# Expert outputs scattered to (choice, token) rows by GpSimd, with a shorter router lag, moved PE fillers and late sums on VectorE

### What is the reference?

```python
# 1: a recurrence over 128 steps, all 16 sequences side by side
for t in range(128):
    r = decay * r + kt * vt                      # k = v = ctx
    inp = (qt * r) @ Wi.T + bi                   # q = layernorm(x)
    gate = sigmoid(inp @ Wg.T + bg)
    state = tanh((gate * state + (1 - gate) * inp) @ A.T + inp @ Bm.T)
    out[t] = state @ Wo.T + bo
# 2: 24 experts, each token goes to its two best ones
xn = layernorm(x); scores = xn @ gate_w + gate_b
topk_val, topk_idx = top_k(scores, 2); gates = softmax(topk_val)
y_e = gelu(xn @ w1[e] + b1[e]) @ w2[e] + b2[e]   # 128 -> 512 -> 128
x = x + xn + sum over the two choices of gate * y_e
# 3: attention over ctx per sequence, with a mask by length, then tanh(concat(query, c) @ W_out.T + b_out)
# 4: RMS norm, attention between the 16 heads of each token, then 8 dense experts mixed by a softmax
```

### What was edited?

Recurrence and router: `BEHIND` goes from 4 to 3, and the projection, the statistics, the norm, the scores, the ranks and the scatter of a tile move to earlier steps. There are 24 fillers before the loop, one in each lead-in step, two per step in the last two tiles and for 16 steps behind the last one, none in steps 0 and 1 of the tiles between, and 14 before the first expert. The products of the context with Win move into the loop. The zero fills are shared by SyncE (experts 0 to 5), ScalarE (6 to 14) and GpSimd (15 to 23).

Experts: each scattered row has one more word, the row of (choice, token) where its output goes; ScalarE makes the second copy of the rows. VectorE takes the larger of that word and the tile's own row (so a zero row goes to a dump), and GpSimd scatters the output tile by it; there are four output buffers instead of two, and the loop of SyncE is written out. The sums that found the gather rows fall away.

Last stage: each half of the (choice, token) rows is loaded by four plain DMAs, from SyncE and from ScalarE, once all stores have landed. Two sums of the last three sequences (`LATE`) move from GpSimd to VectorE.

```diff
-ZERO_AT = (0, 4, 8, 12, 18, 24)
+ZERO_AT = (0, 6, 15, 24)
+Y_AT = (0, 2, 6, 11, 16)
+YG = [g for g in range(4) for _ in range(Y_AT[g], Y_AT[g + 1])]
+LW = D + 1
 ZG = len(ZERO_AT) - 1
-AHEAD, BEHIND = 3, 4
+AHEAD, BEHIND = 3, 3
 
 
...
-        lists = nc.dram_tensor("lists", (NE * CAP, D), F32, kind="Internal").ap()
-        said = nc.dram_tensor("said", (NT * P, D), F32, kind="Internal").ap()
+        lists = nc.dram_tensor("lists", (NE * CAP, LW), F32, kind="Internal").ap()
+        said = nc.dram_tensor("said", (NT * P + 2 * TOK, D), F32, kind="Internal").ap()
         res_dram = nc.dram_tensor("res_dram", (TOK, D), F32, kind="Internal").ap()
-        route_dram = nc.dram_tensor("route_dram", (4, TOK), F32, kind="Internal").ap()
+        route_dram = nc.dram_tensor("route_dram", (2, TOK), F32, kind="Internal").ap()
         rows_dram = nc.dram_tensor("rows_dram", (3, NROW), BF16, kind="Internal").ap()
...
-        xin, xsT, yS = tiles_a[:, 0:4, :], tiles_a[:, 4:6, :], tiles_a[:, 6:8, :]
+        xin = sb("xin", [P, 4, LW])
+        rows_y = sb("rows_y", [P, 8], I32)
+        own_row = sb("own_row", [P, NT], I32)
+        xsT, yS = tiles_a[:, 4:6, :], tiles_a[:, 0:4, :]
...
+        def load_y(eng, k):
+
+            y = said[NT * P + k * TOK:NT * P + (k + 1) * TOK, :].rearrange("(t b) d -> t b d", b=B)
+            for g in range(4):
+                some = slice(Y_AT[g], Y_AT[g + 1])
+                eng.dma_start(yg[k][:, some, :], y[:, some, :]).then_inc(ld_y[g], 16)
...
             sp.wait_ge(tab_ok, 1)
+            row = [sp.value_load(tab[1:2, j:j + 1], min_val=0, max_val=NE * CAP - P) for j in range(4)]
+            sp.wait_ge(st_zero[0], 16 * (ZERO_AT[1] - ZERO_AT[0]))
             sp.wait_ge(scattered, 16 * 2 * TILES)
+            for j in range(NT):
+                u = j % 4
+                if j >= 4:
+                    row[u] = sp.value_load(tab[1:2, j:j + 1], min_val=0, max_val=NE * CAP - P)
+                    sp.wait_ge(p_in, j - 3)
+                    sp.wait_ge(rows_ok, j - 3)
+                for zg in range(1, ZG):
+                    if j == ZERO_AT[zg]:
+                        sp.wait_ge(st_zero[zg], 16 * (ZERO_AT[zg + 1] - ZERO_AT[zg]))
+                sp.dma_start(xin[:, u, :], lists[bass.ds(row[u], P), :]).then_inc(ld_in[u], 16)
+
+            for u in range(4):
+                sp.wait_ge(st_y[u], 16 * ((NT - u + 3) // 4))
+            load_y(sp, 0)
...
+            for tile_, step, n, base in ((xn_row[:, :, D:LW].rearrange("p i a -> p (i a)").bitcast(I32), P, TILES, NT * P),
+                                         (xn_row2[:, :, D:LW].rearrange("p i a -> p (i a)").bitcast(I32), P, TILES, NT * P + TOK),
+                                         (own_row[:], P, NT, 0)):
+                g.iota(tile_, pattern=[[step, n]], base=base, channel_multiplier=1,
+                       allow_small_or_imprecise_dtypes=True).then_inc(k_iota, 1)
...
+                if (i := tile(j - 3)) is not None:
+
+                    pool.wait_ge(slot_ok, i + 1)
+                    if i == 0:
+                        pool.wait_ge(k_iota, 7)
+                    for k, source in enumerate((xn_row, xn_row2)):
+                        if k == 1:
+                            pool.wait_ge(row2_ok, i + 1)
+                        pool.indirect_dma_start(lists[:, :], bass.IndirectOffsetOnAxis(ap=sloti[:, k, i:i + 1], axis=0),
+                                                source[:, i, :], None).then_inc(scattered, 16)
...
+            pool.wait_ge(endrow_ok, 1)
+            zero_fill(pool, 2)
...
-                if (i := tile(j - 4)) is not None:
-
-                    pool.wait_ge(slot_ok, i + 1)
-                    for k in range(2):
-                        pool.indirect_dma_start(lists[:, :], bass.IndirectOffsetOnAxis(ap=sloti[:, k, i:i + 1], axis=0),
-                                                xn[:, i, :], None).then_inc(scattered, 16)
+            pool.wait_ge(endrow_ok, 1)
...
-            for zg in range(1, ZG):
-                zero_fill(pool, zg)
...
-            for i in range(0, B + 13):
-                if (t := seq(i)) is not None:
-                    p = t % 2
-                    ge(pool, d_x2, t - 1)
-                    pool.indirect_dma_start(yg[1][:, p, :], None, said[:, :],
-                                             bass.IndirectOffsetOnAxis(ap=rowD[:, 1, t:t + 1], axis=0)).then_inc(gathered[p], 16)
...
+            for j in range(NT + 4):
+                if j >= 4:
+                    o = j - 4
+                    pool.wait_ge(s_y, o + 1)
+                    pool.wait_ge(rows_ok, o + 1)
+                    pool.indirect_dma_start(said[:, :], bass.IndirectOffsetOnAxis(ap=rows_y[:, o % 8:o % 8 + 1], axis=0),
+                                            yS[:, o % 4, :], None).then_inc(st_y[o % 4], 16)
...
+                if (t := seq(i - 11)) is not None and t < LATE:
...
+                if (t := seq(i - 10)) is not None and t < LATE:
...
+                if k == 1 and (i := tile(j - 2)) is not None:
+                    act.wait_ge(ln2_x, i + 1)
+                    s.activation(xn_row2[:, i, 0:D], xn[:, i, :], ACT.Copy).then_inc(row2_ok, 1)
...
+                if k == 5 and (b := tile(j - 1)) is not None:
+                    act.wait_ge(p_kw, b + 1)
+                    s.activation(ctxT[:, tcol(b)], bank[4][:, P:2 * P], ACT.Copy, scale=-1.0).then_inc(s_kw, 1)
...
-            for k, at_ in enumerate((0, 1, 3, 5)):
-                act.wait_ge(p_kw, k + 1)
-                s.activation(ctxT[:, g512(k)], bank[at_][:], ACT.Copy, scale=-1.0).then_inc(s_kw, 1)
-
+            act.wait_ge(endrow_ok, 1)
+            zero_fill(act, 1)
...
+            s.activation(ready[:], rmse[:], ACT.Gelu)
...
+            for u in range(4):
+                act.wait_ge(st_y[u], 16 * ((NT - u + 3) // 4))
+            load_y(act, 1)
...
-            def keep_warm():
-
-                mm(bank[7][:].rearrange("p (r n) -> p r n", r=4), onesb[:], lower[:].unsqueeze(1).to_broadcast([P, 4, P]))
+            def keep_warm(n=1):
+
+                for _ in range(n):
+                    mm(bank[7][:].rearrange("p (r n) -> p r n", r=4), onesb[:], lower[:].unsqueeze(1).to_broadcast([P, 4, P]))
 
             pe.wait_ge(k_shaped, 2)
+            pe.wait_ge(gs_ok, 1)
+            keep_warm(24)
             pe.wait_ge(k_dve, 2)
             for n in range(FIRST, STOP):
                 j, k = divmod(n, STEPS)
+                if n < 0:
+                    keep_warm()
                 if 0 <= n < T:
 
                     pe.wait_ge(gs_ok, n + 1)
                     mm(bank[j % 2][:, k * B:(k + 1) * B], W("AT"), gs[:, n % 2, :], start=False, stop=False).then_inc(u_ok, 1)
-                    keep_warm()
+                    if j >= TILES - 2 and k > 1:
+                        keep_warm(2)
+                    elif j < 2 or k > 1:
+                        keep_warm()
+                if T <= n < T + 2 * STEPS:
+                    keep_warm(2)
                 if k == 0 and (m := tile(j + 1)) is not None:
...
+                if k == 4 and (b := tile(j - 1)) is not None:
+                    pe.wait_ge(x1_ok, b + 1)
+                    mm(bank[4][:, P:2 * P], W("Win"), ctxT[:, tcol(b)]).then_inc(p_kw, 1)
...
-            for c in range(4):
-                mm(bank[(0, 1, 3, 5)[c]][:], W("Win"), ctxT[:, g512(c)]).then_inc(p_kw, 1)
-
             pe.wait_ge(s_wkv, 1)
-            pe.wait_ge(s_kw, NG)
+            keep_warm(14)
+            pe.wait_ge(s_kw, TILES)
...
-                if k == 0 and (i := tile(j - 2)) is not None:
+                if k == 3 and (i := tile(j - 1)) is not None:
...
+                if k == 1 and (i := tile(j - 1)) is not None:
+
+                    dve.wait_ge(p_o, i + 1)
+                    added = mark(v.tensor_tensor(x[:, i, :], bank[4][:, 0:P], x[:, i, :], ALU.add))
...
-                if k == 0 and (i := tile(j - 3)) is not None:
+                if k == 2 and (i := tile(j - 2)) is not None:
...
+                ge(dve, st_y[j % 4], 16 * (j // 4 - 1))
+                v.tensor_tensor(rows_y[:, j % 8:j % 8 + 1], xin[:, j % 4, D:LW].bitcast(I32), own_row[:, j:j + 1], ALU.max).then_inc(rows_ok, 1)
...
-                ge(dve, st_y[j % 2], 16 * (j // 2))
-                v.tensor_tensor(yS[:, j % 2, :], bank[4 + j % 2][:, 0:D], wbuf[:, j % 3, W_B2:WX], ALU.add).then_inc(s_y, 1)
+                ge(dve, st_y[j % 4], 16 * (j // 4))
+                v.tensor_tensor(yS[:, j % 4, :], bank[4 + j % 2][:, 0:D], wbuf[:, j % 3, W_B2:WX], ALU.add).then_inc(s_y, 1)
...
-                if j in (6, 7):
-                    q = j - 6
-                    if q == 0:
-                        dve.wait_ge(bq3, 1)
-                    chain(v.tensor_tensor(tmp_re, pick[q][:], base_e[:].unsqueeze(1).to_broadcast([P, TILES, NE]), ALU.mult))
-                    chain(v.tensor_reduce(route[:, q, :], tmp_re, AX, ALU.add))
```

(69 more changed lines are left out.)

129 lines of the change are left out of this document (57 added, 72 removed).

### Where does the old version spend its time?

The page is one execution under the profiler, slowest core; times in us unless marked ns, Lnnn a source line. Parts: engine busy times, 40 slices in busy tenths (PEclk is TensorE's granted clock), DMA queues, the critical chain, the costliest instruction groups (busy, mean ns, idle before and its releaser), DMA issues. The chain is left out here.

```text
span 461.6 us, 10193 instructions
## 1 busy us (share of the span) xinstructions
PE 397.1 (86%) x2677; PEld 323.4 (70%) x2677; DVE 333.3 (72%) x1293; ACT 240.8 (52%) x956; POOL 204.0 (44%) x233
## 2 busy tenths in 40 slices
PE   1899999999994698999999990597899999999992
PEld 1676767767662298999999880476778878888861
DVE  4576787887647376777676552489999999989930
ACT  2323333333210364455555551677798888887771
POOL 2002345455336752100000005688688787667552
PEclk9999999999855689999999995579999999999997
DMA  8599920000001335222222211110000000000000
GB/s 247 155 406 410 379 83 31 24 29 31 29 18 46 98 115 167 70 65 76 64 64 71 58 48 35 34 25 23 19 18 18 25 18 13 8 8 12 13 16 15
DMA packets 31617, 35.58 MB, mean 77 GB/s; under 512 B 4900, under 2 KB 25834, under 8 KB 31306
## 3 DMA queue, kind: packets, MB, share of 16 engines
q1 hardware_dynamic: 28250, 28.04, 18.2%
q0 software_dynamic: 3024, 6.63, 4.8%
q10 hardware_dynamic: 288, 0.26, 0.3%
HBM read 25.52 MB, written 9.41 MB: 76 GB/s over the span
## 5 line engine op out<-in xcount | busy, mean ns | idle before, releaser
L788 PE MATMUL bank<-ident,wx 128*128 128x128 f32 x608 | 80.3, 279 | 20.1 <-ACT wx L600 15.6
L788 PEld LDWEIGHTS bank<-ident,wx 128*128 128x128 f32 x608 | 70.5, 144 | 33.8 <-issue 18.4
L513 ACT ACTIVATE rT<-bank,wbuf 128x128 f32<-128x128 f32 x220 | 62.9, 369 | 49.0 <-PE bank L660 49.0
L471 ACT ACTIVATE sT<-bank 128x16 f32<-128x16 f32 x128 | 23.6, 184 | 85.4 <-PE bank L660 77.0
L660 PE MATMUL bank<-tiles_a,wbuf 128*128 128x128 f32 x440 | 60.3, 281 | 5.3 <-issue 5.0
L418 POOL DMA_INDIRECT wx<-said,rowD x16 | 22.8, 1427 | 91.4 <-DMA said<-tiles_a 86.9
L660 PEld LDWEIGHTS bank<-gs,wpk 128*128 128x128 f32 x256 | 43.1, 211 | 24.8 <-DVE gs L973 22.6
L660 PEld LDWEIGHTS bank<-tiles_a,wbuf 128*128 128x128 f32 x440 | 54.8, 196 | 7.5 <-DVE tiles_a L1091 4.0
L660 PE MATMUL bank<-wbuf,rT 128*128 128x128 f32 x440 | 58.2, 275 | 0.3 <-ACT rT L513 0.3
L660 PE MATMUL bank<-gs,wpk 128*128 128x16 f32 x256 | 52.0, 279 | 5.2 <-DVE gs L973 1.0
L660 PEld LDWEIGHTS bank<-wbuf,rT 128*128 128x128 f32 x440 | 53.5, 192 | 0.5 <-ACT rT L513 0.5
(11 more groups left out here) (222 smaller groups left out, 822.1 us busy)
## 6 DMA issues: line engine op xcount, KB each, us to landing
wx<-in_wx SPq DMA_DIRECT2D x1, 12336.0 KB, 35.0
tiles_a<-lists SPq DMA_DIRECT2D x55, 64.0 KB, 1.8
said<-tiles_a SPq DMA_DIRECT2D x55, 64.0 KB, 1.7
wx<-in_b SPq DMA_DIRECT2D x1, 1536.0 KB, 39.4
lists<-zeros POOLq DMA_DIRECT2D x20, 64.0 KB, 1.9
ctxT<-in_ctxT SPq DMA_DIRECT2D x1, 1024.0 KB, 9.6
res_dram<-x SPq DMA_DIRECT2D x16, 64.0 KB
x<-res_dram POOLq DMA_DIRECT2D x1, 1024.0 KB, 5.4
```

The lines of the kernel that those rows point to most:

```text
L471: s.activation(sT[:, t * B:(t + 1) * B], bank[t // STEPS % 2][:, t % STEPS * B:(t % STEPS + 1) * B], ACT.Tanh).then_inc(state_ok, 1)
L513: ins = s.activation(hT[:, j % 2, tcol(c)], bank[2 + j % 2][:, tcol(c)], ACT.Gelu, bias=wbuf[:, j % 3, W_B1 + c:W_B1 + c + 1])
L788: return nc.tensor.matmul(o, i, ident[:], start=start, stop=True, is_transpose=True, skip_group_check=True)
```

### How fast was the old version?

| | before |
|---|---|
| time, median of 3 runs | 461.47 us (461.17 to 462.77) |
| profiled execution, its own time | 463.32 us |
| its span in the trace | 461.6 us |
| PE busy | 397.1 us (86%) |
| VectorE busy | 333.3 us (72%) |
| ScalarE busy | 240.8 us (52%) |
| GpSimd busy | 204.0 us (44%) |
| recurrence, first step to last tanh | about 15 to 137 us |
| router tail, up to the first expert transpose | 137 to 161 us |
| experts, up to the last store | 161 to 277 us |
| last stage | 277 to 461 us |

### Did it help?

New time over old: 0.974, so faster.

| | before | after |
|---|---|---|
| time, median of 10 runs in the same session | 462.73 us | 451.07 us |
| ratio after / before | | 0.974, 95% interval 0.9707 to 0.9773 |
| profiled execution, its own time | 463.32 us | 451.11 us |
| its span in the trace | 461.6 us | 449.5 us |
| first tanh | 15.85 | 16.92 |

The milestones are start times in us. The kernel became 2.6% faster. By the differences of the milestones, its span of 12.1 us less is the sum of seven stretches: the recurrence -0.5, from the last tanh to the expert ends -2.8, from there to the first expert transpose **+7.2**, the experts **-7.8**, from the last expert output to the first sum of the last stage -1.1, the last stage up to its last sum -2.5, and from that sum to the end **-4.6**.

What follows compares the result with a forecast made beforehand. Three stages run one behind the other, so a saving counts only if the next stage starts earlier. 4 us (earlier first expert tile) + 7 (experts) + 3 (last stage) = 14 us, 461.5 to 447.5 us, range 439 to 458.

Steps and rivals of the forecast that it cites:

- an earlier first expert tile: Before the experts: recurrence clock and shorter router lag, less time given back to zero fills, start them 4 us before 160.8.
- 3 in the last stage: Last attention and experts: 1 us from plain loads, about 1 from the ramp, 1 from the late sums.
- The term for the experts: Expert tiles: four output buffers, no routing sums on VectorE and an unrolled queue save 55 x 0.13 = 7 us.
- The strongest way to the other side: Experts: scatters of 2.05 plus 0.3 us take 129 us, fills eat the earlier start; 471.5 us, chance of slower 0.08.
- The shorter router lag: Behind the recurrence: takes 3 of the 12 us from the last state to the expert ends at 149.6.
- the clock in the recurrence: About 12 steps at each end run at half clock; more fillers return up to 5 us, 4 taken.
- The hand-over: Experts to last stage: last scatter and plain load need about 6 us instead of 7.15, saving 1 us.
- The ramp up to the first output sum: Start of the last stage: without gathers on GpSimd it gains about 1 us.
- The middle: Middle of the last stage: stays at VectorE's pace, no saving counted.
- the late sums at the end: End of the last stage: the late sums gain 1 us.

### Why the time came near the forecast, with two errors that cancel

The forecast was 447.5 us, 14 below the kernel before, as 4 for an earlier first expert tile, 7 in the experts and 3 in the last stage. Measured were 451.07 us against 462.73 in the same session, and in the traces 12.1 us: the first expert tile 3.8 us later, the experts 7.8 shorter, and all behind the experts 8.1 shorter. The term for the experts was right; that the sum came near in spite of the other two is luck: the forecast for the first expert tile was 7.8 us too good and that for the last stage 5.1 us too small.

- **The main cause: the experts no longer wait for their own stores (5.5 of the 7.8 us in the experts).** With two output buffers VectorE's add stood for 9.7 us, in six waits, until the store of the tile two before had landed. With only that changed, four buffers in the kernel before, the wait was gone, the expert stage went from 115.7 to 110.2 us and the time from 462.14 to 454.07. The forecast's 7 us were right, and half of their reason was named (the buffers, beside the routing sums and the loop); it did not say that the buffers alone would carry 5.5 of the 7.8.
- **The strongest way to the other side did not occur.** It had each scatter at 2.05 us, the longest gather before, and GpSimd as the new limit at 129 us for the experts. A scatter took 1.06 us in the median and 1.58 at most in a tile period of 1.9 us. The price of a gather in the last stage was no price for a scatter in the experts.
- **The step that failed first: 4 us for an earlier first expert tile; it came 3.8 us later.** The shorter router lag did bring the expert ends 3.35 us forward. But the 24 zero fills, issued by three queues at nearly the same time, landed in 5.9 us in the median instead of 1.9, so that the first load of rows was issued at 161.20 us instead of 158.8 and TensorE took it up at 164.65 instead of 160.81. The forecast had counted the issue time of the fills (9 to 13 us on ScalarE, measured 9.30) and not their landing. With the fills spread over the loads of rows, and none on ScalarE, the first transpose followed the expert ends by 11.8 us instead of 18.4, and the kernel took 447.54 us; about half of what that gained was lost again in the experts. The spreading takes away the crowding and ScalarE's nine issues at once, and the trace has the two close together: in the changed kernel TensorE's 14 fillers, which wait for ScalarE, were over at 163.1 us and the load released it at 164.65. So by this trace both had to go for the gain to show; neither was taken away alone.
- **Within that step: 4 us from the clock in the recurrence; -0.5 came.** What was forecast for the two ends came, and more: the first 11 steps behind the first tanh took 10.93 us instead of 13.08, the last 11 took 9.77 instead of 13.21, together 5.6. At the end the granted clock was 1.00 from 124 us on, where it had been 0.50 to 0.54. At the start it is recorded as 1.00 in both traces, so there only the length of the steps, 1.09 us before and mostly 0.88 after, speaks for the lower level. Against that, the fillers ahead of the loop moved the first tanh by 1.07 us, and the 105 steps between the ends took 99.10 us instead of 95.12, since the clock fell in new places (0.58 at 32 to 40 and at 60 to 64 us), where two steps took 1.8 and 1.7 us. The forecast had put the middle at nothing. With a filler put back into every step the fall at 32 us stayed and the steps got longer, so the fillers that were left out are not its cause. Four more profiles of the same recurrence have their falls in other places, and 96.75 to 102.50 us for the same 105 steps; what sets the falls stays open.
- **The step that failed second: 3 us in the last stage; 8.1 came.** The hand-over was counted at 1 us and gave 1.1. The ramp up to the first output sum was counted at 1 us and gave 2.7. The middle was taken to run at VectorE's pace, and nearly did: before the change three sums came 0.4 us late behind a gather of 1.9 us on GpSimd, and that wait is gone, while the last sums came some 1 us slower. With the gathers put back the stretch from the last expert output to the last sum was 4.6 us longer, 2.5 of them in the ramp. For the late sums at the end 1 us was counted, and this is the term that was mis-sized most. Behind the last sum the trace is 4.6 us shorter, since GpSimd's queue closes with a DRAIN of 9.1 us: before the change it began at 452.2 us and alone held the end of the kernel, and afterwards it began at 439.2 and was over before the last store. With the late sums put back the kernel took 454.35 us, with a DRAIN from 442.4 to 452.5 of a span of 452.7.

As a balance: four buffers alone gave 8.1 us, putting back the late sums or the gathers cost 3.3 and 5.5, and the rest of the experts' gain is 2.3, together 19.2. Against that stand 3.8 us that the first expert tile came later, which leaves 15.4, where the traces show 12.1 and the medians 11.7. The parts are too large by some 3 us; that the executions differ in their mean granted clock seems to be one reason, for between the few executions of like clock they are about 7 us (453.6 against 460.5 at 0.937), 3 (454.4 against 451.6 at 0.942 to 0.943) and 4 (455.3 against 451.6 at 0.943 to 0.944), which with the 2.3 and the 3.8 leaves some 12. The intervals of the single runs are about 2 us to either side, so the parts are not known more closely than that.

### What carries over to other kernels?

Look at what stands in front of the producer of an output tile: if a store ends its idle time, try more buffers first (two more gave 5.5 of 7.8 us in the experts here). Put transfers that nobody needs yet behind those that somebody waits for, rather than issuing all of them early from every queue, and check that they don't then stand in the way of the next ones; the landing time, and not only the issue time, belongs in the sum. A clock that rises in the places one looked at may fall in others, so the whole stage has to be measured. And look at the last instruction of each engine's queue: an engine with a long closing DRAIN should finish its work well before the last store, even if another engine must then do its last sums a little slower.

### What did the runs show of the hardware that was not expected?

GpSimd's queue ends in a DRAIN of 9.1 us (10.1 in one run), while those of the other engines took 0.007 to 1.3 us. The list of waits at the end of the kernel before names another engine for it:

```profile
SPq L49 <- PEq L49: 4.8, 1, 4.8
```

SyncE stood for its last 4.8 us, and the wait is put down to TensorE's queue, whose DRAIN was short (1.19 us from 453.5); only the DRAIN rows show GpSimd's running to 461.4. The Trainium skill, "VectorE: DVE Perf Modes", section "The DRAIN you can't avoid", speaks of DRAINs of the runtime, ahead of and behind a kernel, of about 12 ns on all engines. SyncE's 7 ns are of that size and GpSimd's 9.1 us are not; whether the closing DRAINs here are of that kind, no run shows. What GpSimd's waits for was not tried.

The indirect DMAs of 128 rows of 512 bytes cost GpSimd 1.06 us (median) as scatters in the experts; as gathers in the last stage, before the change, 1.44 and 1.78 us (medians of the two lines that issued them, 2.05 at most). Whether the direction or the neighbours on the other engines make the difference was not separated.

The granted clock of TensorE fell to its lower level of 1.2 GHz (0.50 to 0.58 of full speed in stretches of 4 us of the changed kernel and the one with the fills spread) while the engine was busy for 3.85 to 4.00 of the 4 us. Six profiles have nearly the same recurrence, and no two have these falls in the same places; in five of them, with the same instructions on TensorE, it took 119.2 to 123.9 us from the first to the last tanh. What decides it was not found.
